# GpSimd's order in the head loop: the masking of x between the two halves of s_lo, the bias behind y_lo

**Trace summary.** The page is one execution under the profiler, slowest core; times in us unless marked ns, Lnnn a source line. Parts: engine busy times, 40 slices in busy tenths (PEclk is TensorE's granted clock), DMA queues, the critical chain, the costliest instruction groups (busy, mean ns, idle before and its releaser), DMA issues.

```text
span 1374.5 us, 24293 instructions
## 1 busy us (share of the span) xinstructions
PE 1276.5 (93%) x7101; PEld 1212.8 (88%) x7101; DVE 1067.6 (78%) x2477; ACT 715.0 (52%) x1680; POOL 686.5 (50%) x587
## 2 busy tenths in 40 slices
PE   2589999999998999999899998999999899999998
PEld 2489889898998989899898998989899898998998
DVE  8877777878778787887878778787887878777764
ACT  3554554555455454554555455455555555455442
POOL 6445455545646454455645545454464644545431
PEclk8699999999999999999999999999999999999999
DMA  6302121221222112122121222122132121222111
GB/s 199 76 31 75 65 88 57 72 82 51 79 76 69 61 69 76 61 88 79 55 77 53 77 76 88 49 78 84 38 92 77 54 77 69 68 70 88 57 43 47
DMA packets 65219, 98.63 MB, mean 72 GB/s; under 512 B 14186, under 2 KB 47658, under 8 KB 65202
## 3 DMA queue, kind: packets, MB, share of 16 engines
q1 hardware_dynamic: 65202, 98.42, 22.4%
HBM read 56.23 MB, written 42.17 MB: 72 GB/s over the span
## 4 chain that ended last, share of the span: by engine, by line
PE 58%; DVE 25%; issue 9%; ACT 7%; DVEq 1%; DMA 0%; POOL 0%; SPq 0%; ACTq 0%
PE ps_base L1107 32%; PE ps_base L1129 7%; DVE state L878 5%; PE ps_y L1091 5%; PE ps_y L1098 5%; DVE gate L909 4%; DVE balance L907 4%; PE ps_u L1069 4%; ACT cross L638 4%; PE ps_u L1083 3%; DVE state L865 2%; DVE before L906 2%; ACT cross L637 1%; ACT u_hi L615 1%; PE ps_h L1121 1%
## 5 line engine op out<-in xcount | busy, mean ns | idle before, releaser
L1107 PE MATMUL ps_base<-w_hi,y_hi 128*128 128x388 f32 (+1 forms) x1536 | 527.0, 343 | 0.0
L1107 PE MATMUL ps_base<-w_lo,y_hi 128*128 128x388 f32 (+1 forms) x1536 | 520.6, 339 | 0.0
L1107 PE MATMUL ps_base<-w_hi,y_lo 128*128 128x388 f32 (+1 forms) x1536 | 519.9, 338 | 0.0
L355 POOL TENSOR_TENSOR s_lo<-state,s_hi 128x512 fp32r<-128x512 f32 x127 | 147.9, 1165 | 369.1 <-ACT s_hi L643 369.1
L1107 PEld LDWEIGHTS ps_base<-w_hi,y_hi 128*128 128x128 f32 x1536 | 289.0, 188 | 6.8 <-issue 6.6
L1107 PEld LDWEIGHTS ps_base<-w_lo,y_hi 128*128 128x128 f32 x1536 | 288.8, 188 | 0.0
L1107 PEld LDWEIGHTS ps_base<-w_hi,y_lo 128*128 128x128 f32 x1536 | 288.4, 188 | 0.0
L878 DVE TENSOR_TENSOR state<-state,cross 128x128 f32<-128x128 f32 x384 | 140.7, 366 | 131.5 <-ACT cross L638 122.1
L637 ACT ACTIVATE cross<-state,tab 64x128 f32<-64x128 f32 x384 | 153.4, 400 | 143.0 <-DVE state L878 139.7
L361 POOL TENSOR_TENSOR y_lo<-ym,y_hi 128x512 fp32r<-128x512 f32 x64 | 83.0, 1296 | 255.9 <-ACT y_hi L653 255.9
L865 DVE SCALAR_TENSOR_TENSOR state<-state,tab 128x128 f32<-128x128 f32 x384 | 158.2, 412 | 11.3
(11 more groups left out here) (161 smaller groups left out, 1946.2 us busy)
## 6 DMA issues: line engine op xcount, KB each, us to landing
x_slot<-in_x_dram SPq DMA_DIRECT2D x64, 512.0 KB, 3.3
out_dram<-x_slot SPq DMA_DIRECT2D x63, 512.0 KB, 2.6
tab_dram<-comb SPq DMA_DIRECT2D x64, 129.5 KB, 2.4
toep<-k_dram SPq DMA_DIRECT2D x64, 128.0 KB, 3.2
tab<-tab_dram SPq DMA_DIRECT2D x63, 129.5 KB, 3.1
stage<-in_L_ffn_W_base_dram SPq DMA_DIRECT2D x8, 512.0 KB, 6.7
bias_rows<-in_L_ffn_b_base_dram SPq DMA_DIRECT2D x1, 512.0 KB, 6.4
stage<-in_L_ffn_A_dram SPq DMA_DIRECT2D x1, 512.0 KB, 3.4
```

Of the source, the lines that this page charges most:

```text
L355: engine.tensor_tensor(s_lo[:, a:b, :], state[:, a:b, :], s_hi[:, a:b, :].bitcast(F32), ALU.subtract).then_inc(s_lo_ready, 1)
L1107: mm = pe.matmul(ps_base[s][:, 0:SEG[s + 1] - SEG[s]], y[:, c, :], w[:, c, SEG[s]:SEG[s + 1]], start=(c == 0 and n == 0), stop=(c == NC - ...
```

**Starting point.**

| what | value |
|---|---|
| median of 3 runs | 1384.47 us (1381.29 to 1386.23) |
| span of the profiled execution | 1374.5 us |
| busy share PE / PEld / DVE / ACT / POOL | 93% / 88% / 78% / 52% / 50% |
| chain that ended last, by engine | PE 58%, DVE 25%, issue 9%, ACT 7% |
| POOL xm L519 (masking of x), 64 times | mean 2440 ns |
| POOL x_slot L524 (bias), 64 times | mean 2402 ns |
| DVE gate L909, 128x8, 64 times | mean 1924 ns |
| DVE gate L911, 128x8, at 723.12 us | 0.17 us |
| DVE balance L907, 128x64, 64 times | mean 1550 ns |
| PE ps_h L1121 waits for DVE hw L915 | 55.3 us in 30 waits, longest 3.8 |
| four heads, from one masking (700.90 us) to that four later (783.14 us) | 82.24 us |
| start of PE ps_u L1069 (turning of x) in four heads running | 708.47, 727.52, 750.89, 770.93 us |

**Task.**

```python
# per head h: u = x[:, h, :], 128 x 1024; mask[b, l] = l < length[b]
u_m  = u * mask
y    = causal_conv(u_m, K_h) + u_m * D[h]      # K_h from log_dt, C, A
y    = y * mask
base = y @ W_base.T + b_base                   # 1024 x 1024
logits = y @ W_router.T                        # 8 experts
w    = softmax over the two largest logits, zero elsewhere
lora = einsum(y @ A[e], w, B[e]) * 2           # rank 16
out[:, h, :] = x[:, h, :] + base + lora
```

**Modification.** Only GpSimd's program changes, and only its order. In a head it did f_lo, s_lo (both halves), the masking, the bias, then y_lo. Now it does f_lo, the first half of s_lo, the masking, the second half of s_lo, y_lo, then the bias; the table products at j = 0 still come last. The same instructions run with the same operands, and the waits go with them.

```diff
@@ -562,14 +562,15 @@
                 if i_left(i, 1):
                     low_states(pool, i + 1, 0)
-                    low_states(pool, i + 1, 1)
                 if i_left(i, 3):
                     pool.wait_ge(u_turned, 2 * i + 6)
                     loads = 16 * (H // UNROLL) if t is None else 16 * t + 16 + 16 * ((j + 3) // UNROLL)
                     mask_x(i + 3, (j + 3) % UNROLL, loads)
+                if i_left(i, 1):
+                    low_states(pool, i + 1, 1)
+                    low_y(pool, i + 1, 1)
+                if i_left(i, 3):
                     add_bias(i + 3, (j + 3) % UNROLL)
-                if i_left(i, 1):
-                    low_y(pool, i + 1, 1)
                 if j == 0 and t is not None:
                     tables(pool, t + 1)
```

**Estimate beforehand.** Two loops bound a head: TensorE's own work (19.06 us) and VectorE's loop. Added waits less relief and spare time gave 4.9 us per four heads, 73 in 15 rounds, some 4 behind, less overlap: 1457 us, range 1424 to 1482.

**Outcome.** Slower: a run takes 3.0% more time than it did.

The kernel after takes 1425.72 us (median of 4 runs, 1424.48 to 1426.37), the kernel before 1385.06 us (4 runs): ratio 1.0299, 95% interval 1.0279 to 1.0318. It is 40.7 us slower.

A forecast was written before the change was run, and what follows sets the result against it.

The forecast's parts named there:

- The main cause: VectorE operations on two SBUF operands stand still while GpSimd runs one; the 128x8 compare takes 2.01 us, its twin 0.17.
- The routing's relief: The masking leaves VectorE's routing, saving 1.85 us per head, and about 3.95 at j = 0, where the bias also hit.
- The bias before the change: In plain heads of the kernel before, the bias met only VectorE operations that read PSUM and cost nothing.
- The added waits: In VectorE's state chain, one step waits 1.9 us for the masking and the first step 1.9 us for the bias.
- VectorE's spare time: Between hw's end and TensorE's turning of it, about 0.5 us to spare in a plain head, none at j = 0 and 1.
- Behind the loop: After the 15 rounds, the change adds some 4 us more.
- The strongest way to faster: The chain's waits for ScalarE absorb both operations; shorter routing saves 75 us, giving 1310; faster by over 0.3% had chance 0.06.

**Why the prediction was right, and which sizes were off.**

The direction and the mechanism were right, the size was not. Forecast was 1457 us with a range of 1424 to 1482; the kernel took 1425.7. The slowdown was put at 73 us for 15 rounds and 4 behind them, less a little, 72.5 in all, and came out at 40.7. That the time still lay inside the range, by 1.7 us, is luck and the width of the range.

**The main cause, right.** A VectorE operation on two SBUF operands stands still until GpSimd's running operation ends. The change put the masking of x (2.44 us) and the bias (2.42 us) under the state chain, which sets VectorE's loop. There the chain's scalar_tensor_tensor grew from 412 to 963 ns in the mean, 384 times, and the states of a head took 3.2 to 3.8 us longer; the routing got 1.8 to 1.9 us back (4.0 at j = 0). Issuing the same two operations in four pieces each, in the same order, took the kernel from 1425.7 to 1337.5 us, which shows that the length of each single GpSimd operation is what costs, not its bytes. The Trainium skill states in SBUF — State Buffer, section "Who interferes with whom", that a VectorE instruction with two SBUF inputs contends with a GpSimd instruction that reads SBUF, and that the port pair which the two share is an exclusive lock. By that rule, the trace agrees: the stopped chain operations end 0.15 us behind GpSimd's, a 128x8 compare 0.02 us behind, and an operation with one SBUF input isn't stopped. In the kernel before, the reduce at 720.83, between two stopped operations and under the masking (720.61 to 723.07), takes its usual 0.22 us:

```profile
719.46 1.34 DVE L907 TENSOR_TENSOR balance<-before 128x64 f32<-128x64 f32 x1
720.83 0.22 DVE L908 TENSOR_REDUCE rank<-balance 128x8 f32<-128x64 f32 x1
721.08 2.01 DVE L909 TENSOR_TENSOR gate<-rank,rank_limit 128x8 f32<-128x8 f32 x1
723.12 0.17 DVE L911 TENSOR_TENSOR gate<-gate,weight 128x8 f32<-128x8 f32 x1
```

**The routing's relief, right.** Forecast 1.85 us per head and 3.95 at j = 0; measured 1.88, 1.78 and 1.84 at j = 1, 2 and 3, and 3.98 at j = 0. It exists only because both operations leave: with the masking moved alone the kernel took 1457.8 us, with the bias alone 1448.8, both slower than with both moved (1425.7), because what stays slides under the routing or stays there.

**The bias before the change, right with a slip.** The forecast said that in plain heads it met only operations that read PSUM. It also met a multiplication of two 128x8 SBUF operands, the last of the rows above. That one had started 0.02 us ahead of the bias (723.14) and kept its 0.17 us, so the bias cost nothing there all the same. The product hw, which reads PSUM, took 0.35 us under the bias, as it does after the change with no GpSimd operation beside it.

**The added waits, mis-sized.** The forecast gave 1.9 us to each of the two collisions. In a plain head the time from the start of one chain operation to the start of the next grew from 0.47 to 2.10 us under the bias and from 0.85 to 2.49 us under the masking, 1.63 and 1.64. Before the change the two pairs stand like this:

```profile
711.38 0.34 DVE L865 SCALAR_TENSOR_TENSOR state<-state,tab 128x128 f32<-128x128 f32 x1
711.85 0.29 DVE L878 TENSOR_TENSOR state<-state,cross 128x128 f32<-128x128 f32 x1
...
715.14 0.35 DVE L865 SCALAR_TENSOR_TENSOR state<-state,tab 128x128 f32<-128x128 f32 x1
715.99 0.29 DVE L878 TENSOR_TENSOR state<-state,cross 128x128 f32<-128x128 f32 x1 [0.49 <-ACT cross L638]
```

The forecast counted to the end of GpSimd's operation and added the whole VectorE operation behind it; in fact only 0.15 of its 0.35 us was left then. Under the masking the chain operation also started 0.23 us behind it; it grew by 2.0 us, of which the wait for ScalarE took up 0.4. So the states grew by 3.15 and 3.30 us at j = 2 and 3, where 3.8 was forecast, and by 3.4 at j = 0, where 4.5 was. At j = 1 they grew by the forecast 3.8, but not for its reason: the two collisions came to 3.1 us there, and 0.7 are later steps that GpSimd's table products stop, since these now start behind the bias. The forecast had no such term.

**VectorE's spare time, mis-sized in part.** Forecast 0.5 us at j = 3 from the gap between hw and its turning; measured by the stretch from hw to the next u_lo, which fell from 4.95 to 4.69 us, 0.26. The gap closed as forecast, from 0.55 to 0.06 us, but once TensorE has to wait, the turning takes 0.33 us instead of 0.11 until the next matmuls start. The errors in the waits and in the spare time partly cancelled: 1.20 us against 1.45. At j = 2 the forecast of +0.9 implies about 1.0 us to spare, and 0.90 was there (5.59 to 4.69); that head lost only 0.48 us because its waits were shorter.

**TensorE's clock, left out.** While TensorE waits for hw it idles, and some of these waits are followed by matmuls at half the clock, 1.2 GHz instead of 2.4: the mean granted clock from the turning of hw to the next u_lo is then 0.71 to 0.76, and 1.00 otherwise. In the kernel before, 10 of 14 heads at j = 0 lost 1.2 to 1.6 us that way behind an idle of 2.85 us, and none at j = 1, behind one of 0.8. After it, 6 of 14 at j = 0 and 9 of 15 at j = 1, these nine behind an idle of 2.9: -0.49 and +0.87 us in the mean. So j = 0 gained 1.03 us where a loss of 0.5 was forecast, and j = 1 lost 2.79 where 2.0 was forecast.

**The sum.** Forecast per four heads 0.5 + 2.0 + 0.9 + 1.45 = 4.85 us; in the traces -1.03 + 2.79 + 0.48 + 1.20 = 3.44. Behind the loop 4 us were forecast and 1.2 measured. The spans differ by 50.1 us, so 22 of the 32 us by which the slowdown was put too high lie in the forecast's terms; the other 9 are that the timed runs before the change were slower than the profiled one.

The strongest way to faster, that waits for ScalarE would absorb both operations (1310 us), didn't come: of the 2.0 us by which the masking lengthens its operation they absorbed 0.4, of the bias's 1.6 nothing.

**What to carry to other kernels.**

Before GpSimd work with SBUF operands is moved into a gap of GpSimd's, look at what VectorE does in that gap: a two-SBUF-operand operation there waits for the rest of it (a compare took 2.01 us instead of 0.17), a PSUM-reading one doesn't (0.35 us with and without the bias beside it), and a chain whose steps are short and on the critical path is a bad place. Such an operation's price isn't its own; it can't be added up move by move, since whatever stays behind slides into the freed place. If it can't be kept away from VectorE's chain, issue it in pieces: 0.6 us more GpSimd work for each of the two brought 88 us here. Pieces in the old order were not tried, so whether the new order is any good with them stays open.

**What the runs showed of the hardware.**

VectorE gets in at the boundary of two GpSimd operations that follow each other without a gap. In the full change the chain's tensor_tensor at 740.75 us waited out s_lo (to 740.98) and ended at 741.13, although the masking stood right behind s_lo, and the next chain operation, at 741.16, then waited for the masking (to 743.38). That the four pieces bring 88 us fits this.

An idle of TensorE of the same length isn't always followed by the lower clock. At j = 0 after the change all 14 waits for hw last 2.30 us; 8 of the stretches behind them take 4.7 us and 6 take 5.8 to 5.9. Windows of the trace after the change, the same work at j = 1, behind a wait of 2.91 us, and at j = 2, behind one of 0.26 (us, busy times of PE, PEld, DVE, ACT and POOL, granted clock, DMA share, GB/s):

```profile
622.20:626.70 4.50, 4.47 (x16) 3.90 (x17) 2.18 (x5) 0.84 (x2) 0.00 (x0) 0.62 0.04 11
644.00:647.10 3.10, 3.07 (x17) 2.81 (x18) 2.34 (x5) 0.85 (x2) 0.00 (x0) 1.00 0.04 12
```

A mean granted clock of 0.62 means that most of the first stretch ran at 1.2 GHz (0.5 on this scale); the same work took 4.5 us instead of 3.1. This is also the likely reason why the kernel before spreads over 1378 to 1386 us, while its profiled span, 1374.5 us, lies below all of them, and so why the spans differ by 50 us and the timed runs by 41. In its seven runs on the other chip the span goes from 1376.5 us at a mean granted clock of 0.970 to 1383.5 at 0.965; the profiled one had 0.972. Were the four undisturbed heads at j = 0 slowed as well, that would be some 5 to 6 of the 9 us. How many were slowed in the timed runs no trace shows, and the rest is open.
